# Bit masks in a table gelu, ones beside each head's values, and halved norm sums in a decoder kernel

**Trace summary.** One profiled execution on the slowest core, in us unless ns is written; L12 is line 12 of the kernel. 1 busy time (PEld: TensorE's weight loads), 2 busy tenths in 40 slices (PEclk: granted clock), 3 DMA queues, 4 the chain that ended last, 5 costly groups with the idle time before them and its releaser, 6 DMA issues. The chain is left out here.

```text
span 1223.6 us, 20582 instructions
## 1 busy us (share of the span) xinstructions
PE 1051.7 (86%) x8450; PEld 727.5 (59%) x8451; DVE 656.8 (54%) x1095; ACT 467.8 (38%) x741; POOL 114.0 (9%) x210
## 2 busy tenths in 40 slices
PE   7998999878888899977878879999997379999995
PEld 6886566666666676654545545655554246566663
DVE  2354244379999533357666566788884612222321
ACT  2332455576777444434334324344332011111110
POOL 0000000000000000000000000000000014334342
PEclk9999999989999899989899699999997689999998
DMA  9400000000000000000000050000001501011110
GB/s 284 122 1 1 1 2 2 1 1 1 1 1 1 1 1 2 1 11 4 7 4 1 1 206 10 18 19 26 20 19 52 190 18 32 28 35 34 34 34 16
DMA packets 29515, 38.02 MB, mean 31 GB/s; under 512 B 8528, under 2 KB 25916, under 8 KB 28413
## 3 DMA queue, kind: packets, MB, share of 16 engines
q1 hardware_dynamic: 26557, 28.75, 7.2%
q0 software_dynamic: 2736, 7.08, 2.0%
q10 hardware_dynamic: 144, 1.05, 0.2%
HBM read 30.58 MB, written 6.68 MB: 30 GB/s over the span
## 5 line engine op out<-in xcount | busy, mean ns | idle before, releaser
L1835 PE MATMUL ps<-w_up,hT 128*128 x304 | 135.9, 600 | 0.6 <-ACT hT L1869 0.6
L1835 PEld LDWEIGHTS ps<-w_up,hT 128*128 128x128 f32 x304 | 57.1, 193 | 66.0 <-issue 65.9
L1971 DVE TENSOR_TENSOR hid<-ps,silu 128x1024 f32<-128x1024 f32 x19 | 23.3, 1225 | 117.4 <-ACT silu L1878 117.4
L1844 PE MATMUL ps<-w_down,hidT 128*128 x304 | 70.4, 386 | 2.8 <-DVE hidT L1965 2.8
L940 ACT ACTIVATE rden<-R 128x512 f32<-128x512 f32 x40 | 25.1, 627 | 123.4 <-DVE R L1292 102.1
L1844 PEld LDWEIGHTS ps<-w_down,hidT 128*128 128x128 f32 x304 | 58.8, 194 | 19.0 <-issue 11.7
L1878 ACT ACTIVATE silu<-ps 128x1024 f32<-128x1024 f32 x19 | 19.5, 1024 | 122.5 <-PE ps L1835 122.5
L687 PE MATMUL ps<-XT,w_up 128*128 128x256 f32 x256 | 60.6, 392 | 4.0 <-ACT rstd L953 4.0
L393 PE MATMUL ps<-XT,w_up 128*128 128x256 f32 x256 | 60.1, 383 | 1.1 <-ACT rstd L953 1.1
L1345 DVE TENSOR_REDUCE mx<-ps 128x8 f32<-128x2048 f32 (+1 forms) x24 | 54.9, 2289 | 10.9 <-PE ps L831 10.7
L393 PE MATMUL ps<-oT,w_up 128*128 128x256 f32 x192 | 54.1, 431 | 6.5 <-DVE oT L1374 4.5
(11 more groups left out here) (343 smaller groups left out, 2179.9 us busy)
## 6 DMA issues: line engine op xcount, KB each, us to landing
w_up<-in_e_up SPq DMA_DIRECT2D x7, 1024.0 KB, 8.9
w_down<-in_e_down SPq DMA_DIRECT2D x4, 1024.0 KB, 10.3
XT<-in_x SPq DMA_DIRECT2D x8, 256.0 KB, 5.2
w_up<-in_f_w SPq DMA_DIRECT2D x2, 1024.0 KB, 7.8
residual_rows<-w_down SPq DMA_DIRECT2D x4, 256.0 KB, 2.1
h_rows<-w_down SPq DMA_DIRECT2D x4, 256.0 KB, 2.1
residual_rows<-big SPq DMA_DIRECT2D x4, 256.0 KB, 2.1
h_rows<-big SPq DMA_DIRECT2D x4, 256.0 KB, 2.1
```

The costliest lines, as they stand in the source:

```text
L1835: mm = pe.matmul(ps[0][:, 512 * c:512 * c + 512], hT[:, kt, :], w_up[:, kt, bass.ds(e * (2 * FFE) + 512 * c, 512)], start=kt == 0, stop=kt ...
L1844: mm = pe.matmul(ps[1][:, 1536:1536 + D], hidT[:, P * m:P * m + P], w_down[:, m, bass.ds(e * D, D)], start=m == 0, stop=m == FFE // P - 1)
L1971: dve.tensor_tensor(hid[:, :], ps[0][:, FFE:2 * FFE], silu[:, :], ALU.mult).then_inc(sem("expert_hidden"), 1)
```

**Old kernel.**

| what | value |
|---|---|
| time, median of 3 runs (range) | 1229.72 us (1225.49 to 1232.68) |
| profiled execution, its own time | 1225.41 us |
| its span | 1223.6 us |
| TensorE products, busy | 1051.7 us (86%) |
| VectorE, busy | 656.8 us (54%) |
| ScalarE, busy | 467.8 us (38%) |
| GpSimd, busy | 114.0 us (9%) |
| mean granted TensorE clock | 0.948 |
| TensorE products at line 586 waiting for line 1325, VectorE's maxima | 10.8 us |

**Task.**

```python
def pwlin_gelu_basic(x, mantissa_bits_in, mantissa_bits_out):
    xq = float2fix(x, mantissa_bits_in)             # to multiples of 2^-8
    y = jnp.interp(xq, _PWL_X, _PWL_Y)              # 33 points of gelu on [-4, 4]
    y = jnp.where(xq > 4.0, xq, jnp.where(xq < -4.0, jnp.float32(0.0), y))
    return float2fix(y, mantissa_bits_out)
...
scores = jnp.einsum('bqhd,bkhd->bhqk', q, k) / jnp.sqrt(jnp.float32(D))   # 16 heads of 16
scores = jnp.where(causal, scores, jnp.float32(-1e+30))
p = jax.nn.softmax(scores, axis=-1)
y = jnp.einsum('bhqk,bkhd->bqhd', p, v).reshape(B, T, C)
return y @ proj_w
...
return (x - mu) * jax.lax.rsqrt(var + EPS) * w + b
```

**Change tried.**

- Gelu: the index and the fraction of the table are cut from the bits of the float that holds the rounded value, with two integer masks; the clamp, and the line that handled values over 4, go. The left gelu waits for the index alone.
- Causal attention: the 16 columns next to a head's 16 value columns hold ones, so one product per head and key block gives weighted values and denominators. Even and odd heads go to two banks; ScalarE copies the odd rows, VectorE merges them with the even rows, a shuffle brings each denominator beside its values.
- Norm sums: in a0, x0 and l VectorE adds the two halves of the squares, so one product with ones remains; in m GpSimd does this.
- Second norm of m: GpSimd scales and shifts, except for the last batch.
- Cross attention x1: the masked copy of the scores is a step of its own, and the second block of scores waits for that copy.
- The table of due times is new throughout, the key product of x0 waits for the weights, and one wait in part two goes.

```diff
 def ln_sums(s):
+        if s in HALVED:
+            pe.wait_ge(sem("ln_halved"), nth(HALVED[s], b))
+            pe.matmul(bank(j, 1 if s in ATT else 3)[:, 0:S], const("ones"), rden[j][:, 0:S], start=True,
+                      stop=True).then_inc(sem("ln_sums"), 1)
+            return
...
 def cross_scores(s, tt):
+        elif s == "x0":
+            pe.wait_ge(sem("att_max0"), nth(ATT[s], b))
         else:
-            pe.wait_ge(sem("att_max0"), nth(ATT[s], b))
+            pe.wait_ge(sem("x1_own0"), b + 1)
...
 def m_weigh(b):
-    for den in range(2):
-        for half in range(2):
-            todo = [(par, kb) for kb in range(2) for par in range(2)]
-            for i, (par, kb) in enumerate(todo):
+    for half in range(2):
+        for par in range(2):
+            for kb in range(2):
                 for g in range(4):
                     h = 8 * half + 2 * g + par
-                    lhs = onesexp[:, par, :] if den else vexp[j][:, kb, 32 * h:32 * h + 32]
                     p = probs1[j][:, 4 * g + 2 * half + par, :] if kb else probs[j][:, h, :]
-                    o = 512 * den + S * half
-                    last = pe.matmul(ps[j][32 * g:32 * g + 32, o + P * kb:o + S], lhs, p,
-                                     start=i == 0, stop=i == len(todo) - 1)
+                    last = pe.matmul(bank(j, par)[32 * g:32 * g + 32, S * half + P * kb:S * half + S],
+                                     vexp[j][:, kb, 32 * h:32 * h + 32], p, start=kb == 0, stop=kb == 1)
...
 def m_sums(b):
-    pe.wait_ge(sem("m_squared"), b + 1)
+    pe.wait_ge(sem("m_halved"), b + 1)
...
-    sums(bank(j, 3)[:, 0:S], const("ones"), m_squares[j]).then_inc(sem("m_sums"), 1)
+    pe.matmul(bank(j, 3)[:, 0:S], const("ones"), m_squares[j][:, 0, :], start=True, stop=True)\
+        .then_inc(sem("m_sums"), 1)
...
+def m_other_rows(par):                                       # ScalarE
+        act.wait_ge(sem("att_weighed"), nth(ATT["m"], b))
+        act.activation(second[par][j], bank(j, par), ACT.Identity, scale=const("odd"))\
+            .then_inc(sem("m_second"), 1)
...
 def m_inverse(b):
-    act.wait_ge(sem("att_weighed"), nth(ATT["m"], b))
-    link(act.activation(rden[j][:, :], bank(j, 1), ACT.Ln))
+    act.wait_ge(sem("m_ones_sums"), b + 1)
+    link(act.activation(rden[j][:, :], ones_sums[j], ACT.Ln))
...
+def halve(s):                                                # VectorE
+        dve.wait_ge(sem("ln_squared"), nth(NORM[s], b))
+        dve.tensor_tensor(rden[j][:, 0:S], rden[j][:, 0:S], rden[j][:, S:2 * S], ALU.add)\
+            .then_inc(sem("ln_halved"), 1)
...
+def m_ones_sums(b):
+    dve.wait_ge(sem("m_second"), twice(b, 1))
+    dve.scalar_tensor_tensor(out=ones_sums[j], in0=bank(j, 1), scalar=const("even"), in1=second[0][j],
+                             op0=ALU.mult, op1=ALU.add).then_inc(sem("m_ones_sums"), 1)
+def m_value_sums(b):
+    link(dve.scalar_tensor_tensor(out=value_sums[j], in0=bank(j, 0), scalar=const("even"), in1=second[1][j],
+                                  op0=ALU.mult, op1=ALU.add))
+def m_swap(b):
+    dve.wait_ge(sem("att_rden"), nth(ATT["m"], b))
+    link(dve.stream_shuffle(swapped[j], rden[j][:, :], [i ^ HD for i in range(32)]))
 def m_divided(b):
-    dve.tensor_tensor(oT[j][:, :], bank(j, 0), rden[j][:, :], ALU.mult).then_inc(sem("att_oT"), 1)
+    dve.tensor_tensor(oT[j][:, :], value_sums[j], swapped[j], ALU.mult).then_inc(sem("att_oT"), 1)
...
 def f_index(hf):
-        link(dve.tensor_scalar(value, hidden, MAGIC, MAGIC + 1024, ALU.add, ALU.min))
-        dve.tensor_scalar(index, value, MAGIC + 32, MAGIC64, ALU.subtract, ALU.add)\
+        link(dve.tensor_scalar(value, hidden, MAGIC, 0.0, ALU.add, ALU.add))
+        dve.tensor_scalar(index.bitcast(I32), value.bitcast(I32), -64, None, ALU.bitwise_and)\
...
 def f_fraction(hf):
-        dve.scalar_tensor_tensor(out=value, in0=index, scalar=63 * MAGIC, in1=value, op0=ALU.subtract,
-                                 op1=ALU.subtract).then_inc(sem("f_fraction"), 1)
+        bits = value.bitcast(I32)
+        dve.tensor_scalar(bits, bits, 63, None, ALU.bitwise_and).then_inc(sem("f_fraction"), 1)
...
-def f_over(hf):
-        link(dve.tensor_scalar(fraction, hidden, MAGIC, MAGIC + 1024, ALU.add, ALU.max))
...
 def f_hidden(hf):
-        dve.scalar_tensor_tensor(out=hidden, in0=value, scalar=2 * MAGIC + 1024, in1=over,
-                                 op0=ALU.subtract, op1=ALU.add).then_inc(sem("f_hidden"), 1)
+        dve.tensor_scalar(hidden, value, MAGIC, 0.0, ALU.subtract, ALU.add).then_inc(sem("f_hidden"), 1)
...
+def m_affine(b):                                             # GpSimd, all batches but the last
+    pool.tensor_tensor(h2[j], h2[j], wt["m_ln2_w"].broadcast_to([P, TT, D]), ALU.mult)\
+        .then_inc(sem("m_scaled"), 1)
+    pool.tensor_tensor(h2[j], h2[j], wt["m_ln2_b"].broadcast_to([P, TT, D]), ALU.add)\
+        .then_inc(sem("m_h2"), 1)
```

More of the change, by code:

```diff
@@ L50 @@
 DUE = {
[3 rows of a table removed]
-    "prep": (0, {"weights": 653.335, "masks": 653.345, "ctxT": 820.772, "ctx": 830.601, "k0": 864.451,
-        "kc0": 940.844, "maps": 948.325, "mapc": 1071.598, "bo": 1078.345, "bof": 1094.916, "kc1": 1133.118,
-        "k1": 1178.916, "conv": 1315.944, "turned": 1693.299, "pads": 1693.309}),
[28 rows of a table removed]
[4 rows of a table added]
+    "prep": (0, {"weights": 707.062, "masks": 707.072, "ctx": 789.301, "k0": 843.503, "ctxT": 853.119,
+        "kc0": 859.647, "maps": 902.192, "bof": 917.633, "bo": 926.27, "mapc": 984.265, "kc1": 988.678,
+        "k1": 999.884, "conv": 1320.253, "turned": 1579.852, "pads": 1579.862}),
[28 rows of a table added]
 }
@@ L89 @@
 ATT = {"x0": 0, "x1": 1, "m": 2}
+HALVED = {"a0": 0, "x0": 1, "l": 2}
 Q = {"a0": 0, "x0": 1, "x1": 2, "m": 3}
@@ L170, in shape_constants @@
     put("nth", r + 1)
-    put("left", -MAGIC64 / 256)
-    put("right", -MAGIC64 / 256 + 0.25)
+    put("left", -MAGIC / 256)
+    put("right", -MAGIC / 256 + 0.25)
     put("magic", MAGIC)
@@ L318, in part_one @@
         fk4T = [part(j, 4404, S) for j in two]
-        masked = [part(j, 4660, H * C) for j in two]
+        masked = [[part(j, 4660 + H * C * tt, H * C) for j in two] for tt in range(TT)]
         fH, fB, fC, fE = ([part(j, 2048 * i, 2048) for j in two] for i in range(4))
@@ L327, in part_one @@
         probs1 = [part(j, 4096, 2048, H) for j in two]
+        second = [[part(j, 4096 + 512 * par, 512) for j in two] for par in range(2)]
+        value_sums, ones_sums, swapped = ([part(j, o, 512) for j in two] for o in (5120, 5632, 4096))
         m_squares = [part(j, 6144, 512, 2) for j in two]
@@ L521, in step @@
                     if s == "x0":
+                        pe.wait_ge(sem("weights_loaded"), WEIGHTS_LOADED)
                         pe.wait_ge(*once("ctxT"))
@@ L648, in m_weigh @@
                 j = b % 2
+                if b < 2:
+                    pe.wait_ge(sem("m_ones"), b + 1)
                 pe.wait_ge(sem("att_exp0"), nth(ATT["m"], b))
@@ L709, in f_mean @@
                 pe.wait_ge(sem("f_sum"), b + 1)
-                sums(bank(j, 2)[:, 0:S], const("mean"), half2(R[j])).then_inc(sem("f_mean"), 1)
+                sums(bank(j, 2)[:, 0:S], const("mean"), half2(R[j])).then_inc(sem("mean_product"), 1)
             def l_maps(b):
@@ L763, in l_squares @@
                 j = b % 2
-                pe.wait_ge(sem("l_squared"), b + 1)
+                pe.wait_ge(sem("squared"), b + 1)
                 pe.matmul(bank(j, 1), const("block"), squares[j], start=True, stop=True)\
-                    .then_inc(sem("l_square_sums"), 1)
+                    .then_inc(sem("mean_product"), 1)
             def l_y(b):
@@ L1035, in cross_inverse, with step @@
                 return step
+            def m_other_rows(par):
+                def step(b):
+                    j = b % 2
+                    act.wait_ge(sem("att_weighed"), nth(ATT["m"], b))
+                    act.activation(second[par][j], bank(j, par), ACT.Identity, scale=const("odd"))\
+                        .then_inc(sem("m_second"), 1)
+                return step
             def m_inverse(b):
                 j = b % 2
-                act.wait_ge(sem("att_weighed"), nth(ATT["m"], b))
-                link(act.activation(rden[j][:, :], bank(j, 1), ACT.Ln))
+                act.wait_ge(sem("m_ones_sums"), b + 1)
+                link(act.activation(rden[j][:, :], ones_sums[j], ACT.Ln))
                 act.activation(rden[j][:, :], rden[j][:, :], ACT.Exp, scale=-1.0).then_inc(sem("att_rden"), 1)
@@ L1074, in step @@
                     _, _, index, _ = halves(j, hf)
-                    act.wait_ge(sem("f_fraction"), twice(b, hf))
+                    act.wait_ge(sem("f_index"), twice(b, hf))
                     act.activation(index, index, ACT.Gelu, bias=const("left"), scale=1.0 / 256)\
@@ L1121, in l_square @@
                 act.wait_ge(sem("l_o"), b + 1)
```

(111 more changed lines are left out.)

9 lines of the change are left out of this document (4 added, 5 removed), and 63 rows, old and new, of the table DUE.

**Effect.** New time over old: 1.0138, so slower.

| | before | after |
|---|---|---|
| time, median of 4 runs (range) | 1231.2 us (1225.49 to 1233.04) | 1247.89 us (1242.42 to 1250.7) |
| profiled execution, its own time | 1225.41 us | 1250.1 us |
| its span | 1223.6 us | 1248.3 us |
| TensorE products, busy (count) | 1051.7 us (8450) | 1043.0 us (7874) |
| VectorE, busy | 656.8 us | 645.0 us |

The kernel became slower: after over before is 1.0138, 95% interval 1.0086 to 1.0191. Executions of one and the same kernel differ by up to 1.7% with the granted clock (the kernel before took 1217.99 us at 0.957 and 1238.89 at 0.936), and the ratios leave the slowest of them out, so a ratio need not be that of the two medians. 576 matmul records went, and TensorE's busy time fell by only 8.7 us. (A float32 product of the kernel leaves two records: line 487 of the kernel after is reached 24 times and has 48.

What follows compares the result with a forecast made beforehand. The prediction took VectorE to bind the gelu stage and TensorE the causal stage. Gains of 15 (gelu), 10 (causal), 2 (norm sums) and 3 (cross attention) sum to 30 us, 1229.7 to 1200 us, between 1174 and 1224.

Steps and rivals of the forecast that it cites:

- The 30 us of gain that were forecast: Whole kernel: gelu 15, causal 10, norm sums 2 and cross attention 3 us, taking 1229.7 to 1200 us.
- The masks bring 15 us in the gelu stage: Gelu stage: VectorE loses 28 us over 16 halves, TensorE fills from 84% to about 94%, saving about 15 us.
- The denominators' products are 26.6 us of TensorE, 10 of them kept: Causal stage: products with the ones matrix go, 26.6 us of TensorE; added VectorE work and a longer way leave 10.
- The norm sums bring 2 us: Norm sums: 32 fewer products at 0.29 us are 9.3 us; VectorE's additions in three stages leave net 2.
- Cross attention x1 gains 3 us: Cross attention: the second score block no longer waits for the maximum, saving 3 of that wait's 10.8 us.
- The strongest way to the other side: VectorE order: causal batches wait 3.5 us longer, halvings 0.6; masks run slowly, some 20 us return, 1252 us; slower 0.09.

**Why the prediction missed.**

**The main cause of the slower time is the hand-over from part one to part two, which the prediction had not looked at.** The changed table of due times puts the router sums of the last batch but one behind the last batch's second norm in VectorE's list. The load of the experts' 4 MB of down weights overwrites the scratch that these sums read, so it is issued at 971.4 us instead of 943.7; the last two stores of part one stand behind it in the same SyncE list, are issued some 12 us after their data are there, and land after 9.2 and 7.2 us instead of 2.1. From the last residual sum to the start of part two it is 24.1 us instead of 7.7: 16.4 of the 24.7 us between the two profiled executions, and nearly the 16.7 us between the medians. With these sums alone moved ahead, the changed kernel took 1230.52 us instead of 1247.89 and the hand-over was back at 7.7 us; with them alone moved back in the kernel before, its hand-over grew from 7.7 to 23.9 us. The Trainium skill, "DMA: Bandwidth & Descriptors", section "Queues, rings and completion order", says "On each SDMA engine descriptors are consumed in ring order"; the trace agrees, with 256 KB landing in 7 to 9 us right behind the load and in 2.1 us clear of it.

**The 30 us of gain that were forecast did not come either.** With the hand-over mended the changed kernel took 1230.52 us beside 1233.19 for the kernel before (ratio 1.006, 1.002 to 1.010): nothing near 30 us. Step by step:

- *The masks bring 15 us in the gelu stage, since VectorE bounds it.* The operations were priced rightly: the integer masks take 686 to 694 ns, and VectorE had 26.1 us less to do. What failed is that the stage would then fill TensorE. In the kernel before with the masks alone, TensorE's idle time in the stage fell by 6.9 us only: its wait for the gelu's last step on VectorE went, some 0.75 us a batch, but the norm's products went on waiting for VectorE's residual (1.90 us a batch, 1.70 before) and for ScalarE's squares (0.77 us). And the granted clock of the stage fell from 0.97 to 0.92, so that the same products took 5.7 us more: 1.2 us were left, and the kernel's time was 1.0009 of before (0.997 to 1.0048). A batch took 18.75 us where the clock stayed at 1.00 and 19.4 where it fell to 0.50, against 19.57 before; at full clock throughout that would be 6.6 us over eight batches, an estimate. The lower clock is shown by four kernels: 0.92 in both that had the masks in the old order, 0.97 in both without. What brings a fall stays open: of four waits of 1.90 us in a row two were followed by one and two were not.
- *The denominators' products are 26.6 us of TensorE, 10 of them kept.* Putting them back, with the hand-over mended, costs 15.5 us of TensorE in the causal stage, 6.0 us of its length and 0.7 us of a batch (30.1 for 29.4). The price was too high: without them the weighted-value products that stay took 36.5 us instead of 30.2 (all shapes and both buffers at that line), and the clock was 0.93 instead of 0.97. That part is mis-sized, not reversed. But a causal batch of the kernel before takes 28.9 us, less than either: the rest of the change costs some 1.2 us a batch there, and whether that is the new order or the work given to GpSimd is not shown.
- *The norm sums bring 2 us.* Without the halving the stages took 1.1 us longer. Near enough, and below what the timing can show, but in part by luck. The sum took 0.29 us for a product, 46.5 us over the 160 at their line in the kernel before; those are records, two to a float32 product, so by this line 32 products are 18.6 us and not 9.3. With the halving in a0, x0 and l, 24 products fewer, the products with ones over these stages, f and x1 took 34.0 us instead of 43.8, but TensorE's whole busy time in a0, x0 and l fell by 4.5 us only, and each of VectorE's additions took 0.42 us, as priced.
- *Cross attention x1 gains 3 us.* It took 147.6 us for 143.3. In the kernel with the masks alone, where x1 is unchanged, it took 147.6 as well, at a clock of 0.83, so this stage varies by as much without a change; no gain is seen.
- *Not in the sum: a0.* It takes 93.6 us for 84.8. TensorE's work is the same there (81.6 and 81.4 us); a batch takes 11.5 us for 10.8, and the preparation of later weights and masks now stands ahead of the last batch's maxima on VectorE from 98.7 to 106.5 us. x0 to l give 7.3 us back, and the six stages together take 5.2 us more. A batch of a0 took 11.65 us with the same operations in the old order and 11.8 in the new order without the halving, so either of the two alone makes it longer; through which wait stays open. From a0 to l the same operations took 532.4 us in the old order, 541.3 in the new and 538.8 in the new with the hand-over mended: the new order costs some 6 to 9 us there, in one profiled execution each.
- *The strongest way to the other side: the new order of steps blocks the in-order VectorE, 1252 us.* The cause named, the order on VectorE, was the right one, but that the time came near is luck: it put 3.5 us on each of eight causal batches and 0.6 on each halving, with masks at the slow form's speed. A causal batch took 29.4 us after and 28.9 before, and the masks ran at the fast form's speed. What blocked was mainly one step, once, at the end, where nothing else was left to hide it.

**The step that failed was to price the change stage by stage at an unchanged clock and to give a new table of due times no term where it crosses from one part to the next.** The hand-over, put at nothing, cost 16.4 us; of the gains, the masks' 15 us came to 1.2, the denominators' 10 to 6.0, the norm sums' 2 to 1.1, and the 3 of cross attention x1 did not show. Added up, the gains measured are 8.3 us; the 6 to 9 us of the new order from a0 to l would take them back, an estimate from single executions, not tested by itself. In all, with the hand-over mended, TensorE's busy time over the six stages and part two fell by 14.4 us (1031.6 to 1017.2), where the products that went were priced at 35.9. The other 21.5 came back as slower products: each stretch's busy time times its granted clock, an estimate, adds up to 981 us before and 947 after, 34 less. Part two shows this on products that did not change: 820 records took 225.3 us at a mean clock of 0.94 and 228.6 at 0.92.

**What to carry to other kernels.**

When a schedule is replaced, follow the last batch first: list what each transfer at the border of two phases waits for, and keep a large prefetch well ahead of the last stores in its queue, since one late step in front of it can put the whole load ahead of them (16.4 us here; a load behind the stores was not tried). Work taken off an engine that waits is not time: look at which of TensorE's waits go and which stay, and at whether its granted clock falls. A stage is best judged by length, busy time at an equal count of products and clock together.

**What was not expected of the hardware.**

- The price of standing behind a load: a store of 256 KB took 9.2 and 7.2 us from issue to landing behind 4 MB on the same queue, 2.1 us when clear of it.
- Two router sums of 128x256 on VectorE took 1.48 and 1.36 us for 0.42 while GpSimd multiplied and then added 128x512 values. The timeline of VectorE and then of GpSimd in the kernel after:

```profile
937.31 0.42 DVE L1622 CUSTOM_DVE_ANT_0 w_up<-big,w_up 128x256 f32<-128x256 f32 x1
...
937.65 1.48 DVE L1622 CUSTOM_DVE_ANT_0 w_up<-big,w_up 128x256 f32<-128x256 f32 x1
...
939.17 1.36 DVE L1622 CUSTOM_DVE_ANT_0 w_up<-big,w_up 128x256 f32<-128x256 f32 x1
```

```profile
937.47 1.38 POOL L1710 TENSOR_TENSOR w_down<-w_down,w_up 128x512 f32<-128x512 f32 x1 [1.14 <-DVE w_down L1603]
938.93 1.32 POOL L1713 TENSOR_TENSOR w_down<-w_down,w_up 128x512 f32<-128x512 f32 x1
```

  The two sums that overlap it cost 2.0 us together, once in the kernel; that GpSimd is the reason is read from the overlap, not tested.
- The first residual sum came 29.2, 29.3 and 34.2 us after the start in three kernels whose first stage is the same, so two profiles are better compared from there than from zero.
